# One exponential of 768 columns in place of two of 512 and 256 in a fused two-layer kernel

**Profile.** How to read it: one execution, slowest core, us unless ns; L and a number is a source line. 1 busy time by engine, 2 the same in 40 slices (tenths; PEclk the granted TensorE clock), 3 DMA queues, 4 the chain that set the end, 5 groups by cost and what they waited for, 6 DMA issues and landing times.

```text
span 1016.3 us, 18970 instructions
## 1 busy us (share of the span) xinstructions
PE 943.9 (93%) x5860; PEld 717.4 (71%) x5860; DVE 688.5 (68%) x1451; ACT 468.0 (46%) x871; POOL 342.2 (34%) x605
## 2 busy tenths in 40 slices
PE   8789999999999999999999989986798998999996
PEld 5666866776776776776776666575566777888885
DVE  6475677577577677677577466554465437999998
ACT  4446446445555545546546634542222334444441
POOL 4214214613713713613613532433000028633320
PEclk8899999999999999999999997997899999999999
DMA  7955846436534634644534630166876652544421
GB/s 269 125 149 85 169 159 86 115 145 87 123 145 74 137 145 65 126 166 65 100 138 92 103 123 3 64 217 213 259 236 204 208 180 94 171 131 141 144 83 42
DMA packets 88187, 136.70 MB, mean 135 GB/s; under 512 B 9987, under 2 KB 63939, under 8 KB 86084
## 3 DMA queue, kind: packets, MB, share of 16 engines
q1 hardware_dynamic: 69636, 100.75, 41.3%
q0 software_dynamic: 6144, 16.79, 5.3%
q10 hardware_dynamic: 12352, 18.48, 5.3%
HBM read 79.36 MB, written 55.57 MB: 133 GB/s over the span
## 4 chain that ended last, share of the span: by engine, by line
PE 35%; issue 29%; POOL 15%; DVE 9%; DMA 3%; ACT 3%; SPq 1%; POOLq 0%; DVEq 0%; ACTq 0%
PE PS L2030 7%; POOL PT L1850 6%; PE PS L317 4%; POOL slots_in L664 4%; PE PS L1053 3%; PE PS L1067 3%; PE PS L1025 3%; POOL h L1833 3%; PE PS L373 3%; PE PS L828 2%; PE PS L2013 2%; POOL idle_p L1844 2%; PE PS L340 1%; PE PS L408 1%; DVE tmp L481 1%
## 5 line engine op out<-in xcount | busy, mean ns | idle before, releaser
L1562 DVE TENSOR_REDUCE Mneg<-PS 128x2 f32<-128x1024 f32 (+2 forms) x192 | 194.7, 1042 | 64.8 <-PE PS L1029 63.8
L1317 ACT ACTIVATE PT<-PS 128x512 f32<-128x512 f32 (+1 forms) x384 | 172.6, 530 | 116.2 <-PE PS L1053 114.2
L1844 POOL TENSOR_TENSOR idle_p<-neghalf 128x1 f32<-128x1 f32 x128 | 25.2, 196 | 299.9 <-ACT PT L1317 299.9
L1053 PE MATMUL PS<-qs,ks 96*128 96x512 f32 (+3 forms) x512 | 120.4, 354 | 2.6 <-ACT PT L1317 1.5
L1025 PE MATMUL PS<-ks,qs 96*128 96x256 f32 (+3 forms) x512 | 119.5, 342 | 3.2 <-issue 2.1
L1053 PEld LDWEIGHTS PS<-qs,ks 96*128 96x128 f32 x512 | 87.3, 192 | 37.9 <-ACT PT L1317 18.7
L828 PE MATMUL PS<-xnT,Wgu 128*128 128x512 f32 x384 | 103.2, 410 | 6.2 <-DVE h L1505 6.1
L2030 PE MATMUL PS<-Wes,xbT 128*128 x336 | 98.3, 406 | 4.9 <-DVE yb L2088 2.4
L1850 POOL TENSOR_SCALAR_AFFINE_SELECT PT<-PT 128x256 f32<-128x256 f32 x256 | 98.9, 409 | 0.0
L1067 PE MATMUL PS<-PT,V 128*32 128x512 f32 (+3 forms) x1024 | 88.5, 453 | 4.3 <-POOL PT L1850 3.3
L828 PEld LDWEIGHTS PS<-xnT,Wgu 128*128 128x128 f32 x384 | 69.9, 191 | 29.2 <-DVE h L1505 9.5
(11 more groups left out here) (241 smaller groups left out, 1599.9 us busy)
## 6 DMA issues: line engine op xcount, KB each, us to landing
qs<-qk_parts SPq DMA_DIRECT2D x96, 128.0 KB
ks<-qk_parts SPq DMA_DIRECT2D x96, 128.0 KB
slots_out<-yb ACTq DMA_DIRECT2D x28, 384.0 KB, 3.2
xb<-slots_in SPq DMA_DIRECT2D x83, 128.0 KB, 2.6
qk_parts<-qhl SPq DMA_DIRECT2D x16, 512.0 KB, 2.7
qk_parts<-khl SPq DMA_DIRECT2D x16, 512.0 KB, 3.1
xn2T_parts<-xn2T SPq DMA_DIRECT2D x8, 1024.0 KB, 4.9
xT<-xn2T_parts ACTq DMA_DIRECT2D x7, 1024.0 KB, 4.9
```

Of the source, the lines that this page charges most:

```text
L1053: last = pe.matmul(PS[:, 4 + n, col:col + T - P * kt], ks[:, hd, P * kt:P * kt + P], qs[:, hd, P * kt:T], start=True, stop=True)
L1317: act.activation(PT[:, g % 2, j, 512 * n:512 * n + width], PS[:, 4 + n, 0:width], ACT.Exp, scale=SCALE).then_inc(S["exped"], 1)
L1562: dve.tensor_reduce(out=Mneg[:, 0, qt, heads[0]:heads[-1] + 1], in_=all_of, op=ALU.max, axis=AX.X, negate=True).then_inc(S["maxed"], 1)
```

**Starting point.**

| what | value |
|---|---|
| median of three runs | 1019.04 us |
| the profiled execution: its time, its span | 1018.06 us, 1016.3 us |
| PE busy | 943.9 us (93%) |
| DVE busy | 688.5 us (68%) |
| ACT busy | 468.0 us (46%) |
| POOL busy | 342.2 us (34%) |
| exponentials of the scores (L1317) | 384, 172.6 us busy in the page's group; 116.2 us of idle time ahead of them |
| idle time of PE ahead of the transposed scores (L1053) that ended with an exponential | 1.5 us for the matmuls, 18.7 us for the weight loads |

**Computes.**

```
xn = layernorm(x)
q, k, v = split(xn @ w_qkv.T)                        # 16 heads, HD = 16
attn = softmax(causal(q @ k.T / sqrt(HD)))           # 512 x 512 for a head
s = (attn @ v) @ w_out.T
g = silu(ffn(xn))                                    # gate, up and down, hidden 768
x = x + s * g
# second layer: gated long convolution (FFT) times silu of a top-2-of-20 mixture of experts
```

**Modification.** ScalarE issues two exponentials for a head: one of the 512 columns of bank 4 as before, and one of 768 adjoining columns, all of bank 5 and the first 256 of bank 6, which adds 2 to `exped` at its end and waits for all three parts of the scores. TensorE's first part of a head waits for the first exponential of the head before, its second part for the second exponential (the count 3); its third part has no wait of its own.

```diff
-        WIDTH = (512, 512, 256)
...
                 for n, piece in enumerate(PIECES):
-                    if hd > 0:
-                        pe.wait_ge(S["exped"], 48 * b + 3 * (hd - 1) + n + 1)
+                    if hd > 0 and n < 2:
+                        pe.wait_ge(S["exped"], 48 * b + 3 * (hd - 1) + (1, 3)[n])
...
-                for n, width in enumerate(WIDTH):
-                    act.wait_ge(S["st_ps"], 48 * b + 3 * hd + n + 1)
-                    act.activation(PT[:, g % 2, j, 512 * n:512 * n + width], PS[:, 4 + n, 0:width], ACT.Exp,
-                                   scale=SCALE).then_inc(S["exped"], 1)
+                act.wait_ge(S["st_ps"], 48 * b + 3 * hd + 1)
+                act.activation(PT[:, g % 2, j, 0:512], PS[:, 4, :], ACT.Exp, scale=SCALE).then_inc(S["exped"], 1)
+                act.wait_ge(S["st_ps"], 48 * b + 3 * hd + 3)
+                act.activation(PT[:, g % 2, j, 512:1280],
+                               PS[:, :, :].rearrange("p n t -> p (n t)")[:, 5 * T:5 * T + 768], ACT.Exp,
+                               scale=SCALE).then_inc(S["exped"], 2)
```

**Forecast.** The attention loop was taken as bounded by TensorE. Each batch loses 3 x 0.26 + 0.17 = 0.95 us, eight lose 7.6 us: 1019.0 + 7.6 = 1026.6 us, predicted as 1026 us, range 1019.5 to 1031.

**Outcome.** Change in run time: +1.0%.

The change makes the kernel slower: 1026.83 us (median of 13 runs, 1022.19 to 1035.47) against 1018.52 us for the kernel before in the same comparison (13 runs, 1013.04 to 1023.75). The ratio over all these runs is 1.0104, 95% interval 1.0072 to 1.0136; the two medians alone are 8.3 us apart. The profiled execution took 1027.22 us, its span is 1025.5 us (before 1018.06 and 1016.3 us). Single runs of either kernel lie up to 1.3% apart, so small parts are read from the traces.

A forecast was written before the change was run, and what follows sets the result against it.

The forecast's parts named there:

- The main cause: TensorE's second part of a head's scores waits for the second exponential, at 1.28 us instead of 1.08 us.
- The size of the exponential: On ScalarE, a line through 597 ns for 512 columns and 395 ns for 256 gives about 0.80 us for 768.
- the wait binds at the third head of each group: In a middle group the third head's second part, due at 390.98, is let go at about 391.24: 0.26 us lost.
- ScalarE's saving: ScalarE saves 0.08 us a head; the rival, that exponentials' throughput sets the pace, gives about 1009 us; faster by over 0.5%: 0.08.
- The split by group: Loss per batch element: 0.26 us in each of the first three groups, 0.17 us in the last, 0.95 us together.
- The step that failed: Last group, before the values: 0.33 us already spent waiting for GpSimd absorbs part of 0.20 and 0.30 us, leaving 0.17 us.
- The total: Whole kernel: eight batches lose 7.6 us, 1026.6 us, a little less where other waits swallow some; 1026 us predicted.

**Why the prediction was right, and where a step of it missed.**

The main cause was forecast and is shown: TensorE's second part of a head's transposed scores must wait until its PSUM bank has been read by the exponential of the head before, and with the change it learns that only when the longer exponential ends. (A pass of the loop is one of eight batch elements, with four groups of four heads.) With TensorE's waits changed in this way and the three exponentials left as they were, a pass of the loop took 79.92 us; with the change it takes 79.85 us and before it 78.93 us. The kernel with the waits alone took 1.0136 times the time before (1.0052 to 1.0220), the change 1.0104 (1.0072 to 1.0136). The two lose alike over a pass and not in every group: in the last group the waits alone lost 0.18 us and the change 0.38 us, so about 0.20 of its 0.89 us in that pass is put down to the merged exponential itself, which starts only when all three parts of the scores are there.

- **The size of the exponential, forecast at 0.80 us, was right:** 808 ns were measured. Three in a row took 1.36 us where their durations add to 597 + 597 + 395 = 1589 ns, an overlap of about 115 ns at each of two seams. So the merge saves little: in a middle group the pair took 1.30 us beside 1.36 us (forecast 1.28 us). The Trainium skill, page "ScalarE: Activation LUTs", section "What ACT_TABLE_LOAD costs", gives 186 ns plus 0.833 ns a column for an activation with immediate scale and bias, by which an estimate for 768 columns is 826 ns, and says that activations back to back overlap by about 93 ns. The trace agrees within 3% on the first, and has about 115 ns for the second, which is what counts here.
- **That the wait binds at the third head of each group was right, but it is not the only place.** The gap in the middle group was 0.26 us, the value forecast. The rows of the middle group were taken for the first group too, and there the fourth head had already waited 0.30 us before the change and waits 0.52 us with it (before, then after):

```profile
382.81 0.48 PEld L1053 LDWEIGHTS PS<-qs,ks 96*128 96x128 f32 x3 [0.30 <-ACT PT L1317]
...
387.29 0.47 PEld L1052 LDWEIGHTS PS<-qs,ks 96*128 96x128 f32 x3 [0.52 <-ACT PT L1317]
```

  With the exponential merged in the heads 1 and 4 of a group alone the kernel took 1.0003 times the time before, with heads 2 and 3 alone 1.0104 times: those whose successor follows soon.
- **That ScalarE's saving is worth nothing was right.** ScalarE waits for scores far longer (114.9 us ahead of its first exponentials) than it could save (128 times 0.06 us), and the kernel with half of its exponentials merged in harmless places was no faster.
- **The split by group missed, in two opposite ways.** The sum counted 0.26 us for each of the first three groups and 0.17 us for the last, 0.95 us a pass. From the starts of the groups' transposed scores in one pass (9.68, 19.44, 30.23 us after the first before; 9.86, 19.77, 30.74 us after) the first three lost 0.18, 0.15 and 0.18 us. In the first group TensorE waits for VectorE's maxima anyway, and that wait shrank from 0.70 to 0.43 us (before, then after):

```profile
384.19 0.41 PE L1037 MATMUL PS<-ident,Mparts 128*32 128x128 f32 x2 [0.70 <-DVE Mparts L1573]
...
388.39 0.41 PE L1036 MATMUL PS<-ident,Mparts 128*32 128x128 f32 x2 [0.43 <-DVE Mparts L1574]
```

  The last group up to the values lost 0.38 us (from 37.80 - 30.23 = 7.57 to 38.69 - 30.74 = 7.95 us), not 0.17. The step that failed took the 0.33 us that a weight load waited for GpSimd ahead of the values as slack of TensorE. It was idle time of the weight loads. Before the change the matmuls ahead of the values ran from 414.80 for 0.87 us, to 415.67, and the values began at 415.79, so TensorE itself had about 0.12 us to give; with the change no wait is left there (before, then after):

```profile
414.80 0.87 PE L828 MATMUL PS<-Wqkv,xnT 128*128 128x256 f32 x6
...
419.94 0.88 PE L827 MATMUL PS<-Wqkv,xnT 128*128 128x256 f32 x6
420.75 0.16 PEld L1066 LDWEIGHTS PS<-PT,V 128*32 128x32 f32 x8
```

  The start of the matmuls ahead of the values moved by 0.56 us (from 6.58 to 7.14 us after the group's first scores), where 0.50 us was forecast, and 0.18 us of it were swallowed, not 0.33 us. The misses go opposite ways and nearly cancel: 0.18 + 0.15 + 0.18 + 0.38 = 0.89 us, beside 0.95 us forecast. That the sum came so close is in part luck.
- **The total:** eight passes at 0.92 us are 7.4 us, close to the 7.6 us forecast. The ratio, applied to 1018.52 us, gives 10.6 us, with an interval of 7.3 to 13.8 us; the passes explain its lower end. The rest goes with the clock. Each run has its mean granted clock, and within each kernel the time is longer where that clock is lower. A straight line through the 15 recorded runs of the change gives 1025.8 us at a mean granted clock of 0.97, one through the 19 runs of the kernel before that were taken with the experiments gives 1018.0 us: an estimate of 7.8 us at equal clock, about what the passes give. The same estimate is 1026.1 us with the waits alone, 1018.0 us with the first and fourth heads merged and 1024.6 us with the second and third. In the profiled pair the first and the last passes of the table show it. From 60 to 75 us the granted clock was 0.89 after and 1.00 before, and the first pass took 81.67 instead of 78.79 us; the kernel with the waits alone had 1.00 there and 80.03 us. The seventh pass took 82.34 instead of 78.20 us: with the change it reaches to 623.81 us, and from 610 to 620 us the granted clock was 0.66; before the change it had ended at 613.83 us, with 1.00 from 600 to 610 us. The mean over the runs was 0.965 with the change and 0.970 before; whether the new waits make the clock lower was not tried.

**What to carry to other kernels.**

Before two reads of PSUM are merged into one, ask who waits for the first of them to end: a merge moves that release to the end of the longer instruction, and where the producer is the bottleneck, one release 0.2 to 0.3 us later costs more than the instruction saves. The Trainium skill, page "PSUM — Partial Sum Buffer", section "PSUM bank collisions raise a hardware error", says to guard PSUM with semaphores by bank and quadrant, or more simply by bank; no run here leaves such a guard out. In this kernel the read over two banks made one guard of two, and the timeline shows its price: in the last group the third head's second part started 1.41 us after the second head's first exponential, where it had been 1.14 us. To judge it, compare the end of the read with the time at which the next writer of that bank is due, head by head: merging where the writer comes late was free here, and where it comes soon it cost nearly the whole loss (0.83 of 0.92 us a pass). And read slack from the matmuls, not from the weight loads: idle time of the loads (0.33 us) was mostly time in which the matmuls still ran.

**What the runs showed that was not expected.**

The kernel with the late waits alone and the kernel with the change have nearly the same pass (79.92 and 79.85 us), and they lose it in different groups: the first loses more in the first three (0.25 to 0.28 us beside 0.15 to 0.18), the second in the last (0.18 beside 0.38). And a wait's cost is spread by its neighbours: 0.26 us of gap at the third head of a middle group became 0.15 to 0.18 us of group, since the waits for GpSimd behind it shrank (in the second group from 0.23 to 0.16 us at the weight loads ahead of the values).
